# Four row slots and per-tile parameter rows in the expert stage of a fused graph-convolution and mixture-of-experts kernel

### Which function is being tuned?

```python
h = gelu(einsum('nd,edf->enf', x_flat, w1) + b1[:, None, :])      # N 4096, D 256, DFF 1024, 8 experts
out = einsum('enf,efd->end', h, w2) + b2[:, None, :]
res = x_flat[None, :, :] + out
normed = (res - mean(res)) * rsqrt(var(res) + 1e-6)
expert_out = normed * gamma[:, None, :] + beta[:, None, :]
y = einsum('end,ne->nd', expert_out, gates)                       # two gates of a token are not zero
t = t + y
```

### What does the change do?

All of it lies in the expert stage. The rows have four slots instead of two, and a slot has beside it the gamma, beta and b2 rows of its tile's expert, loaded for every tile; the load of all experts' rows is gone. The float32 gelu is written back into its PSUM bank instead of one of two scratch tiles in SBUF, behind the bf16 one. TensorE waits for VectorE's subtraction, not for gelu, before it writes that bank again. VectorE, not GpSimd, adds b2 to the rows; gate and index are read from the slot and no longer copied. The output rows have two buffers. The row and parameter loads of tile s+3 wait for the output additions of tile s-1. The loop over tiles is unrolled by four, not by two.

```diff
-        gbb = carve(3 * E * N).rearrange("p (g e n) -> p g e n", g=3, e=E)
-        hf = [carve(2 * TILE).rearrange("p (c k) -> p c k", c=2) for _ in range(2)]
+        gb = [carve(3 * N).rearrange("p (g n) -> p g n", g=3) for _ in range(NB)]      # NB = 4
-        xrow = [carve(2 * ROW).rearrange("p (a c) -> p a c", a=2) for _ in range(2)]
+        xrow = [carve(2 * ROW).rearrange("p (a c) -> p a c", a=2) for _ in range(NB)]
...
         def tiles(eng, step):
-            step(0, None, 0, 0)
-            step(1, 0, 1, 0)
-            with eng.Fori(1, NT // 2 - 1) as i:
-                step(2 * i, 2 * i - 1, 0, i)
-                step(2 * i + 1, 2 * i, 1, i)
-            for s in range(NT // 2 * 2 - 2, NT):
-                step(s, s - 1, s % 2, s // 2)
-            step(None, NT - 1, NT % 2, NT // 2)
+            for s in range(NB):
+                step(s, s - 1 if s else None, s, 0)
+            with eng.Fori(1, NT // NB) as i:
+                for j in range(NB):
+                    step(NB * i + j, NB * i + j - 1, j, i)
+            for s in range(NT // NB * NB, NT):
+                step(s, s - 1, s % NB, NT // NB)
+            step(None, NT - 1, NT % NB, NT // NB)
...
# SyncE
+            def load_gb(t, j):
+                e = sp.value_load(tab[0:1, bass.ds(t + NT, 1)], min_val=0, max_val=E - 1)
+                rows_e = ebc.rearrange("(g e) n -> g e n", g=3)[:, bass.ds(e, 1), :].rearrange("g e n -> g (e n)")
+                sp.dma_start(gb[j], rows_e.partition_broadcast(P)).then_inc(s_gb[j], 16)
...
-            sp.dma_start(gbb, ebc.rearrange("(g e) n -> g e n", g=3).partition_broadcast(P)).then_inc(s_gbb, 16)
+            load_gb(0, 0)
+            load_rows(firsts[2], 2)
+            load_gb(1, 1)
+            load_rows(firsts[3], 3)
+            load_gb(2, 2)
+            load_gb(3, 3)
...
-                sp.wait_ge(s_r0, s + 1)
-                sp.wait_ge(s_mt, s + 1)
-                load_rows(first_row(s + 2), q)
+                sp.wait_ge(s_add, 32 * s)
+                load_rows(first_row(s + 3), (j + 3) % NB)
+                load_gb(s + 3, (j + 3) % NB)
# TensorE
-                            pe.wait_ge(s_g, FC // 2 * (s - 1) + c // 2 + 1)
+                            pe.wait_ge(s_lo, FC // 2 * (s - 1) + c // 2 + 1)
# ScalarE
-                    if not first(s) or j >= 2:
-                        act.wait_ge(s_lo, FC // 2 * s + j - 1)
-                        act.activation(hf[j % 2][:, c % 2, :], hp, ACT.Gelu, bias=b)
-                        last = act.activation(hhi[q][:, c, :], hp, ACT.Gelu, bias=b)
+                        act.activation(hhi[q][:, c, :], hp, ACT.Gelu, bias=b)
+                        last = act.activation(hp, hp, ACT.Gelu, bias=b)
# VectorE
-                        tt(hlo[q][:, 2 * j:2 * j + 2, :], hf[j % 2], hhi[q][:, 2 * j:2 * j + 2, :], ALU.subtract).then_inc(s_lo, 1)
+                        tt(hlo[q][:, 2 * h:2 * h + 2, :].rearrange("p c k -> p (c k)"), bank[h][:],
+                           hhi[q][:, 2 * h:2 * h + 2, :].rearrange("p c k -> p (c k)"), ALU.subtract).then_inc(s_lo, 1)
...
+                    dve.wait_ge(s_gb[o], 16 * (u + (j + NB - 1) // NB))
                     r = r0[p]
+                    tt(r, xrow[o][:, :, 0:N], gb[o][:, 2:3, :].broadcast_to([P, 2, N]), ALU.add)
...
-                    if not first(m):
-                        dve.wait_ge(s_add, 32 * m)
+                    if not first(m, 2):
+                        dve.wait_ge(s_add, 32 * (m - 1))
-                        last = ts(yo[:, a, :], r[:, a, :], gi[p][:, a, 0:1], None, ALU.mult)
+                        last = ts(yo[p][:, a, :], r[:, a, :], xrow[o][:, a, N:N + 1], None, ALU.mult)
# GpSimd
-                    pool.wait_ge(s_row[q], 16 * (u + 1))
-                    if not first(s, 2):
-                        pool.wait_ge(s_add, 32 * (s - 1))
-                    pool.tensor_tensor(r0[q], xrow[q][:, :, 0:N], gbb[:, 2, bass.ds(e, 1), :].broadcast_to([P, 2, N]),
-                                       ALU.add)
-                    pool.tensor_copy(gi[q], xrow[q][:, :, N:N + 2]).then_inc(s_r0, 1)
```

More of the change, by code:

```diff
@@ L47 @@
 ROW = 260
+NB = 4
 WCH = 8
@@ L179, in metaformer_kernel @@
         used[0] = 0
-        gbb = carve(3 * E * N).rearrange("p (g e n) -> p g e n", g=3, e=E)
-        hf = [carve(2 * TILE).rearrange("p (c k) -> p c k", c=2) for _ in range(2)]
+        gb = [carve(3 * N).rearrange("p (g n) -> p g n", g=3) for _ in range(NB)]
         hhi = [carve(FC * TILE // 2, BF16).rearrange("p (c k) -> p c k", c=FC) for _ in range(2)]
         hlo = [carve(FC * TILE // 2, BF16).rearrange("p (c k) -> p c k", c=FC) for _ in range(2)]
-        xrow = [carve(2 * ROW).rearrange("p (a c) -> p a c", a=2) for _ in range(2)]
+        xrow = [carve(2 * ROW).rearrange("p (a c) -> p a c", a=2) for _ in range(NB)]
         r0 = [carve(2 * N).rearrange("p (a n) -> p a n", a=2) for _ in range(2)]
-        gi = [carve(4).rearrange("p (a c) -> p a c", a=2) for _ in range(2)]
         xth = [wtail[:, q * TILE:(q + 1) * TILE].bitcast(BF16).rearrange("p (d k) -> p d k", d=2) for q in range(2)]
         xtl = [wtail[:, (2 + q) * TILE:(3 + q) * TILE].bitcast(BF16).rearrange("p (d k) -> p d k", d=2) for q in range(2)]
-        yo = wtail[:, 4 * TILE:4 * TILE + 2 * N].rearrange("p (a n) -> p a n", a=2)
+        yo = [wtail[:, 4 * TILE:4 * TILE + 2 * N].rearrange("p (a n) -> p a n", a=2),
+              carve(2 * N).rearrange("p (a n) -> p a n", a=2)]
         mst = carve(12).rearrange("p (a s) -> p a s", a=2)
@@ L192, in metaformer_kernel @@
         mvv, mrs = carve(2), carve(2)
-        tab_c = hf[0].rearrange("p c k -> p (c k)")[:, 0:NT * E]
+        tab_c = work[:, 3 * E * N:3 * E * N + NT * E]
         tab = sb("tab", [P, 2 * NT + E], I32)
@@ L227, in metaformer_kernel @@
         s_cnt, s_tab, s_ncol, s_pads = sem("count_mm"), sem("table"), sem("row_counts"), sem("pads")
-        s_gbb, s_row = sem("expert_rows_in"), [sem(f"xrow_in{q}") for q in range(2)]
+        s_gb, s_row = [sem(f"expert_rows_in{j}") for j in range(NB)], [sem(f"xrow_in{j}") for j in range(NB)]
         s_mt, s_xh, s_xl, s_mm1, s_g, s_lo, s_mm2 = (
             sem("xT_mm"), sem("xT_hi"), sem("xT_lo"), sem("mm1"), sem("gelu"), sem("h_lo"), sem("mm2"))
-        s_r0, s_res, s_mvar, s_mpw, s_yo = (sem("x_plus_b2"), sem("res"), sem("res_var"), sem("res_rstd"), sem("y_rows"))
+        s_res, s_mvar, s_mpw, s_yo = (sem("res"), sem("res_var"), sem("res_rstd"), sem("y_rows"))
         s_add, s_zero = sem("added"), sem("padding_out")
@@ L311, in load_rows @@
                 sp.dma_start(xrow[q], xbuf[bass.ds(row, TILE), :].rearrange("(a p) c -> p a c", p=P)).then_inc(s_row[q], 16)
-            row_0, row_1 = first_row(0), first_row(1)
+            def load_gb(t, j):
+                e = sp.value_load(tab[0:1, bass.ds(t + NT, 1)], min_val=0, max_val=E - 1)
+                rows_e = ebc.rearrange("(g e) n -> g e n", g=3)[:, bass.ds(e, 1), :].rearrange("g e n -> g (e n)")
+                sp.dma_start(gb[j], rows_e.partition_broadcast(P)).then_inc(s_gb[j], 16)
+            firsts = [first_row(t) for t in range(NB)]
             sp.wait_ge(s_wlo, 4 * B)
@@ L316, in _, with tile_step @@
             sp.wait_ge(s_sc, 64 * B + 32)
-            load_rows(row_0, 0)
-            load_rows(row_1, 1)
+            load_rows(firsts[0], 0)
+            load_rows(firsts[1], 1)
             sp.wait_ge(s_x1s, 16 * B)
-            sp.dma_start(gbb, ebc.rearrange("(g e) n -> g e n", g=3).partition_broadcast(P)).then_inc(s_gbb, 16)
-            def tile_step(s, m, q, u):
-                if s is None or beyond(s, NT - 2):
+            load_gb(0, 0)
[4 more added lines that the diff above has]
+            load_gb(3, 3)
+            def tile_step(s, m, j, u):
+                if m is None or s is None or beyond(s, NT - 3):
                     return
-                sp.wait_ge(s_r0, s + 1)
-                sp.wait_ge(s_mt, s + 1)
-                load_rows(first_row(s + 2), q)
+                sp.wait_ge(s_add, 32 * s)
+                load_rows(first_row(s + 3), (j + 3) % NB)
+                load_gb(s + 3, (j + 3) % NB)
             tiles(sp, tile_step)
@@ L523, in _, with tile_step @@
             transpose_rows(0, 0)
-            def tile_step(s, m, q, u):
-                p = 1 - q
+            def tile_step(s, m, j, u):
+                q, p = j % 2, 1 - j % 2
                 if s is not None:
@@ L545, in tile_step @@
                     if not first(s) and not beyond(s, NT - 1):
-                        transpose_rows(p, u + q)
+                        transpose_rows((j + 1) % NB, u + (j + 1) // NB)
                 if m is not None:
@@ L663, in _, with tile_step @@
                 split_x(s, s)
-            def tile_step(s, m, q, u):
+            def tile_step(s, m, j, u):
                 if s is None:
                     return
+                q = j % 2
                 e = act.value_load(tab[0:1, bass.ds(s + NT, 1)], min_val=0, max_val=E - 1)
```

(45 more changed lines are left out.)

### Where does the old version spend its time?

The page is one execution under the profiler, slowest core; times in us unless marked ns, Lnnn a source line. Parts: engine busy times, 40 slices in busy tenths (PEclk is TensorE's granted clock), DMA queues, the critical chain, the costliest instruction groups (busy, mean ns, idle before and its releaser), DMA issues.

```text
span 863.4 us, 20539 instructions
## 1 busy us (share of the span) xinstructions
PE 767.6 (89%) x5469; PEld 637.8 (74%) x5470; DVE 596.2 (69%) x1916; ACT 441.3 (51%) x1063; POOL 320.0 (37%) x320
## 2 busy tenths in 40 slices
PE   1869999999999999715999999999999999999991
PEld 1646777777777777514888888888888888888881
DVE  6933787888887888752666666766666666766663
ACT  2315565565555555314566655555556665555550
POOL 4300022233222223331345544455545554445543
PEclk9869999999999999956999999999999999999996
DMA  9000222323332233336232223322333222332322
GB/s 330 10 26 12 89 96 87 92 91 101 108 120 85 85 98 95 103 113 219 39 50 44 48 43 49 49 46 40 49 49 49 44 47 44 49 49 38 48 39 24
DMA packets 45499, 62.51 MB, mean 72 GB/s; under 512 B 4449, under 2 KB 34913, under 8 KB 45217
## 3 DMA queue, kind: packets, MB, share of 16 engines
q1 hardware_dynamic: 29984, 42.11, 16.3%
q0 software_dynamic: 14400, 19.02, 13.6%
q10 hardware_dynamic: 1088, 1.07, 0.4%
HBM read 36.58 MB, written 25.60 MB: 72 GB/s over the span
## 4 chain that ended last, share of the span: by engine, by line
PE 38%; issue 33%; POOL 10%; DMA 8%; DVE 7%; DVEq 1%; POOLq 1%; ACT 1%; SPq 0%; ACTq 0%
PE bank L558 19%; PE bank L541 16%; POOL xbuf L1113 7%; DMA o<-wlo_x,work 4%; DMA work<-xbuf 2%; PE bank L515 2%; DVE work L732 2%; POOL work L1155 1%; DMA wlo_x<-xin 1%; DVE work L708 1%; POOL work L1148 1%; DVE wlo_x L1070 1%; DMA xbuf<-work 1%; DVE work L1065 1%; POOL o L1159 1%
## 5 line engine op out<-in xcount | busy, mean ns | idle before, releaser
L676 ACT ACTIVATE work<-bank,cst 128x256 f32<-128x256 f32 x312 | 152.7, 489 | 182.8 <-PE bank L541 163.3
L558 PE MATMUL bank<-whi,work 128*128 x1248 | 206.7, 273 | 9.6 <-issue 8.0
L541 PE MATMUL bank<-wlo_x,whi 128*128 128x256 bf16 x1248 | 208.0, 274 | 0.0
L1159 POOL DMA_INDIRECT o<-wlo_x,work x78 | 133.5, 1711 | 113.7 <-DVE wlo_x L1070 98.5
L541 PE MATMUL bank<-wlo_x 128*128 128x256 bf16 x624 | 170.8, 274 | 0.0
L558 PE MATMUL bank<-wlo_x,work 128*128 x624 | 170.1, 273 | 0.0
L1041 DVE TENSOR_TENSOR work<-work 128x512 bf16<-128x512 f32 x156 | 105.1, 693 | 80.2 <-ACT work L677 80.2
L677 ACT ACTIVATE work<-bank,cst 128x256 bf16<-128x256 f32 x312 | 154.0, 494 | 0.0
L558 PEld LDWEIGHTS bank<-whi,work 128*128 128x128 bf16 x1248 | 119.2, 98 | 30.5 <-issue 17.1
L541 PEld LDWEIGHTS bank<-wlo_x,whi 128*128 x1248 | 122.7, 98 | 14.6
L1121 POOL TENSOR_TENSOR work<-work 128x2 f32<-128x2 f32 x16 | 12.0, 749 | 219.1 <-DVE work L899 219.1
(11 more groups left out here) (188 smaller groups left out, 1174.0 us busy)
## 6 DMA issues: line engine op xcount, KB each, us to landing
work<-wall SPq DMA_DIRECT2D x48, 256.0 KB, 3.2
work<-xbuf SPq DMA_DIRECT2D x39, 260.0 KB, 2.7
wlo_x<-xin SPq DMA_DIRECT2D x4, 1024.0 KB, 11.4
cst<-wall SPq DMA_DIRECT2D x16, 256.0 KB, 3.1
o<-wlo_x SPq DMA_DIRECT2D x16, 256.0 KB, 2.2
work<-ebc SPq DMA_DIRECT2D x1, 3072.0 KB, 12.3
cst<-pack SPq DMA_DIRECT2D x1, 2033.0 KB, 13.4
o<-wlo_x,work POOLq DMA_INDIRECT x78, 3.9
```

Of the source, the lines that this page charges most:

```text
L541: last = pe.matmul(hp, wt[:, col:col + P], xt[q][:, d, :], start=(n == 0), stop=(n == 5))
L558: last = pe.matmul(bank[6 + a][:, 0:N], ht[p][:, c, a * P:(a + 1) * P], wt[:, col:col + N], start=(n == 0), stop=(n == 3 * FC - 1))
L676: act.activation(hf[j % 2][:, c % 2, :], hp, ACT.Gelu, bias=b)
L1159: pool.indirect_dma_start(out=out, out_offset=bass.IndirectOffsetOnAxis(gi[1 - q][:, a, 1:2].bitcast(U32), 0), in_=yo[:, a, :], in_offset= ...
```

### How long did it take before?

| | |
|---|---|
| time, median of 3 runs | 861.97 us (861.07 to 863.95) |
| profiled execution: its time, its span | 865.13 us, 863.4 us |
| TensorE (PE) busy | 767.6 us (89%) |
| VectorE (DVE) busy | 596.2 us (69%) |
| ScalarE (ACT) busy | 441.3 us (51%) |
| GpSimd (POOL) busy | 320.0 us (37%) |
| row load of a tile, 260 KB, from issue to landing (median) | 2.7 us |

### What was expected?

The prediction took TensorE to bound the expert stage and counted only two gains on the path: 861.97 - 1.3 (start) - 0.9 (end) = 859.8 us, with a range of 856.8 to 865.5.

### Did it help?

New time over old: 0.9841, so faster.

The changed kernel took 849.85 us (median of 4 runs, 846.04 to 850.43) against 862.82 us before (median of 4 runs); the ratio is 0.9841, 95% interval 0.9811 to 0.987. The prediction was 859.8 us with a range of 856.8 to 865.5: the sign was right, the size, 2.2 us by its own sum, was a sixth of the 13.0 us that came. The profiled execution after took 846.04 us, the quickest of the four, with a span of 844.2 us.

The account below looks back on a forecast made before the run.

Parts of the forecast that it names:

- That TensorE bounds the stage: Expert stage, 600 to 700 us: TensorE busy 97.52 of 100 us, so time freed on other engines gains nothing.
- the margin gets thinner: Row load, issued once additions of four tiles back land: rows there near 604.8, transposes at 606.36, some 1.5 us left.
- The start, -1.3 us: Stage start: third transpose came 1.29 us late for a row buffer held by GpSimd's pass; four slots save 1.3 us.
- The end, -0.9 us: Stage end: next to last power on GpSimd starts at 842.18 behind the pass, variance ready near 841.3; saves 0.9 us.
- Parameter rows, an estimated 1.5 us of transfer per tile: Loads behind the row load: 384 KB more per tile, 1.5 us of transfer, which might run into the additions.
- The predicted slower end of 870 us: Expert loop: delayed additions make row loads miss transposes, TensorE stands perhaps 0.3 us in 35 tiles; slower at 0.21.
- ScalarE's wait for a scratch slot, put at nothing: Expert stage, ScalarE: dropping its wait for a scratch slot frees time that nobody waits for.

### Why was the prediction wrong?

The main cause of the gain is the row load, the DMA that brings a tile's 256 rows to the slot from which TensorE transposes them. Before, it waited for GpSimd's 1.26 us pass, which still read the slot that the load refills, and was issued a mean of 3.0 us ahead of the transposes that need it; it takes 2.7 us to land. In the changed kernel it is issued 4.4 us ahead. Between 500 and 800 us the rows landed a mean of 0.3 us ahead of the transposes before and 1.7 us after, and TensorE stood 0.45 us per tile before and 0.00 after, and the loop gave 14.9 of the 19.2 us between the two profiled spans. With four row slots and the gelu in its bank, but GpSimd's pass kept, the kernel took 0.9778 of the time of before; with the gelu in its bank and two slots, 0.9946. So the slots are worth 1.7%; the unrolling by four that they need made 0.9986 by itself, an interval of 0.9973 to 1.0.

How a load that lands just in time still costs is seen in two neighbouring tiles of the kernel before:

```profile
660.28 0.38 SPq L311 DMA_DIRECT2D work<-xbuf  x1
...
663.45 0.60 PE L515 MATMUL bank<-cst,work 128*128 128x128 f32 x4
663.93 0.39 PE L558 MATMUL bank<-whi,work 128*128 x2
...
671.84 0.37 SPq L311 DMA_DIRECT2D work<-xbuf  x1
...
674.63 0.66 PE L515 MATMUL bank<-cst,work 128*128 128x128 f32 x4
675.73 0.39 PE L558 MATMUL bank<-whi,work 128*128 x2 [0.45 <-issue]
```

Issued 3.17 us ahead, the rows had landed at about 662.9, and the second product (L558) followed the transposes (L515) by 0.48 us. Issued 2.79 us ahead, they came as TensorE wanted them, and it followed by 1.10 us. TensorE's sequencer, the part that takes its instructions in order, is held at the wait for the rows; behind the transposes in its stream stands the read of the expert number from a table. That read is in the trace (instructions of TensorE's sequencer on its line: duration in ns least/median/most, first and last start), over the whole run, for the first of the two tiles and for the second:

```profile
L520 PEldq TENSOR_LOAD <-tab x78: 296/304/636, 396.2 to 837.7; - x78
...
L520 PEldq TENSOR_LOAD <-tab x1: 297/297/297, 663.0 to 663.0; - x1
...
L520 PEldq TENSOR_LOAD <-tab x1: 302/302/302, 674.7 to 674.7; - x1
```

From the start of the read to the second product it took 0.97 and 0.99 us. In the first tile the sequencer was let through 0.49 us before the transposes began, in the second not at all. The same holds in each of the 31 tiles of the kernel before, from tile 4 on (counted from 0), that lost time here: the product started 0.87 to 1.00 us after the read, and the read started at most 0.49 us ahead of the transposes. The transposes cover 0.44 us of that chain, so up to 0.66 us of it lies bare (1.10 against 0.44 us). The read itself is 0.30 us of the chain; the rest are register instructions and waits behind it. The landings tell the same: in the traces of the seven kernels that keep this read behind the transposes, 106 tiles of the loop are seen to have their rows 0.7 us or more ahead of the transposes, and TensorE stood behind the transposes in none of them. The profile puts the time down to "issue", and the matmul durations overlap part of it, so in the loop next to nothing is put down to the row load. With the read moved to the head of the step the gap behind the transposes closed and the kernel took 857.4 us against 864.4.

The Trainium skill, DMA: Bandwidth & Descriptors, section Latency and other measured facts, gives a `tensor_load` a floor of about 600 ns. The trace does not agree: the 78 such reads on TensorE had a median of 304 ns and the shortest took 296, about half, and the measurement decides.

Point by point:

- **That TensorE bounds the stage, so that time freed on the other engines is time that nobody waits for.** This step failed. The busy share of 97.52% and the period of 11.4 us were taken as TensorE's own work. Its work is 10.92 us: 96 matmuls of 0.109 us and 0.44 us of transposes, as the rows of before show too. The other 0.45 us per tile, in the mean, it stood, for a load that waited for GpSimd's pass.
- **That the margin gets thinner, as the row load is now behind the additions of the finished rows, with 1.5 us left before the transposes.** This is where the cause was misread. The sum for the new kernel was close (issue 4.4 us ahead, a mean of 1.7 us left). The same sum on the kernel before, in the tile that the prediction used (load issued at 603.42, landing 2.7 us later at 606.1, transposes at 606.36), leaves 0.24 us: that load was already the one that these transposes needed, and the change widened the margin.
- **The start, -1.3 us for the third tile's late rows.** That wait is gone, and the stretch from the first transposes to those of tile 4 (tiles counted from 0) is 1.4 us shorter. Of that, 1.6 us came up to the third tile's transposes; the next period was 0.6 us longer, as TensorE stood 0.8 us in the second product of the first tile, and the one after it 0.4 us shorter.
- **The end, -0.9 us, as the next to last power on GpSimd (the -0.5 power of the variance) stood behind its pass.** The stretch from the last transposes is 1.4 us shorter. Of that, 0.5 us is the gap behind these transposes (0.91 us before, 0.44 after), which is the loss of the loop once more; 1.0 us is left for the end itself. From the start of that tile's second product VectorE's last step of the variance starts as early in both kernels, 17.2 us later, and the power 0.8 us earlier in the changed one. But the prediction had the variance ready near 841.3, and its own row of before has that step last 0.92 us, to 842.03, 0.15 us ahead of the power; it takes 0.17 us in most tiles. It ran while GpSimd's pass did, and no run shows whether the pass stretched it or held the power.
- **Parameter rows, an estimated 1.5 us of transfer per tile, as a risk to the additions.** They took 6.8 us from issue to landing, over four times the estimate, and the DMA share in the loop rose from 0.29 to 0.47. In the loop nothing waited for them. The predicted slower end of 870 us did not come.
- **ScalarE's wait for a scratch slot, put at nothing.** Taken away alone it was worth 0.5%. In that kernel GpSimd's first indirect DMA of a tile took 1.61 us and not 1.88, and the row loads came 0.1 us earlier in the mean (3.11 us ahead and not 3.01); the losses then alternate between about 0.6 us and none. That the one led to the other is not shown.

The changed kernel is not the quickest of these: the kernel with four slots, GpSimd's pass and one load of all parameter rows was quicker still, 0.9778 against 0.9841, intervals apart. The traces show where: in the changed kernel the second product of the first tile lasted 1.0 us longer than the 5.24 us of the others, and tiles 8 and 9 lost 1.1 us together, as their row loads were issued only 3.1 and 2.7 us ahead. Its loads wait for the output additions, while the four-slot kernel's wait for the pass and are issued over 20 us ahead, so not all of this is the price of the parameter rows. In the two kernels made from the changed one (the split of the rows later; the row load held back) that first product was 3.3 and 3.8 us too long. That this is also why three of the four executions of the changed kernel took 850 us and one 846 was not tried.

### What carries over to other kernels?

When an engine seems full, work out its period from its instruction count and their spacing, and compare with the measured period; a busy share of 97.5% stood beside 4% of idle time here. A prefetch that lands just before its consumer is late, by up to 0.66 us here, if the consumer's instruction stream has register reads behind that wait: give it a whole period (a third or fourth slot), which was worth 1.7% here. When checking whether a change thins a margin, work out the margin of the kernel before by the same sum.

### What did the runs show of the hardware?

A small load's landing stretches with what else is in flight. In the first 30 us of the stage the four parameter loads of 384 KB had a median of 12.7 us and the four row loads 5.7 us, against 6.8 and 2.6 us over the whole run.

After a semaphore wait TensorE's sequencer needs about 1 us from a register read to the first matmul behind it: 0.87 to 1.00 us in 31 tiles of the kernel before, of which the read is 0.30 us.

TensorE's stand at the start fell together with a block of instructions that the DMA engines brought late. In the changed kernel with the row load held back TensorE stood inside its second product, where the program has no wait:

```profile
416.81 0.27 PE L570 MATMUL bank<-whi,work 128*128 x1
419.94 0.36 PE L570 MATMUL bank<-whi,work 128*128 x1 [2.86 <-issue]
```

The one 16 KB packet of an instruction queue in that stretch falls between 417 and 419 us, and TensorE goes on at 419.94. All eight traces sort this way. In the three kernels with parameter rows per tile the stage's first 16 KB packet starts at 413.5 (the changed kernel), 417.0 (split later) and 417.4 us (row load held back), and TensorE stands 0.83, 2.67 and 2.86 us inside that product. In the five with one load of all parameter rows it starts between 403 and 408 us, and TensorE does not stand there. This is read from the traces; no run isolated it, and no row names the engine that a packet is for. The Trainium skill, Runtime: NRT & Kernel Launch, section Instruction fetch mechanics, says that each engine's instruction memory is refilled in 16 KiB blocks over a DMA queue of its own, and that this is mostly hidden; these packets have that size, and here, if the reading is right, it was not hidden.

A stand costs more than itself. Behind the one of 2.86 us the granted clock, 1.00 (2.4 GHz) until then, was 0.50 (1.2 GHz) from 421 to 423 us and 0.66 over the five from 420, in which TensorE made 32 matmuls and not 48 (columns of the windows as above: us, busy us and instructions of PE, PEld, DVE, ACT, POOL, clock, DMA share, GB/s):

```profile
420.00:425.00 5.00, 5.00 (x32) 3.83 (x33) 2.36 (x7) 0.89 (x3) 0.79 (x1) 0.66 0.02 5
425.00:430.00 5.00, 5.00 (x48) 4.53 (x46) 3.10 (x7) 5.00 (x15) 2.67 (x2) 1.00 0.17 15
```
